# The first slot of a unit that takes filler matmuls: 5 or 10

**Profile.** The page is one execution under the profiler, slowest core; times in us unless marked ns, Lnnn a source line. Parts: engine busy times, 40 slices in busy tenths (PEclk is TensorE's granted clock), DMA queues, the critical chain, the costliest instruction groups (busy, mean ns, idle before and its releaser), DMA issues.

```text
span 2407.2 us, 28860 instructions; the slowest of 8 cores (2391.7 to 2407.2 us)
## 1 busy us (share of the span) xinstructions
PE 1683.9 (70%) x8793; PEld 625.3 (26%) x8793; DVE 660.7 (27%) x1515; ACT 1499.6 (62%) x1821; POOL 166.6 (7%) x324
## 2 busy tenths in 40 slices
PE   1358888888778654667764687888878884657774
PEld 1232232322223221123332132232322322112231
DVE  3441111122222231234554211111111113123554
ACT  3347877777667645536662477877777773555554
POOL 0000000000000100000000000001010100000000
PEclk9759999989899867788886799999999896779887
DMA  3320000001111031125553200000000002112443
GB/s 114 128 92 12 16 13 14 15 25 39 30 37 44 17 94 54 34 95 176 180 178 124 66 12 18 16 13 16 13 17 12 17 12 72 51 55 84 150 166 140
DMA packets 51592, 148.06 MB, mean 62 GB/s; under 512 B 14193, under 2 KB 15857, under 8 KB 51442
## 3 DMA queue, kind: packets, MB, share of 16 engines
q1 hardware_dynamic: 31986, 91.41, 12.0%
q0 software_dynamic: 19456, 54.81, 6.6%
HBM read 108.17 MB, written 33.82 MB: 59 GB/s over the span
## 4 chain that ended last, share of the span: by engine, by line
PE 43%; ACT 17%; DMA 13%; issue 12%; DVE 12%; DVEq 1%; ACTq 0%; SPq 0%; POOLq 0%; POOL 0%
PE psS L499 9%; DMA rbsb<-rrd 6%; ACT pt L509 5%; PE psO L520 4%; PE psM L423 4%; PE psM L520 4%; PE psM L454 3%; DMA rrd<-fbuf 3%; PE psO L525 3%; PE psM L525 3%; PE psO L454 3%; ACT fbuf L537 3%; PE psS L731 2%; ACT fbuf L539 2%; PE psO L423 2%
## 5 line engine op out<-in xcount | busy, mean ns | idle before, releaser
L509 ACT ACTIVATE pt<-psS 128x1024 bf16<-128x1024 f32 x1024 | 1030.0, 1023 | 536.1 <-PE psS L504 452.1
L504 PE MATMUL psS<-qf,kf 64*128 64x512 bf16 x1024 | 426.9, 417 | 0.0
L499 PE MATMUL psS<-qf,kf 64*128 64x512 bf16 x1024 | 426.8, 417 | 0.0
L520 PE MATMUL psM<-pt,vp 128*65 128x512 bf16 x512 | 210.9, 412 | 99.2 <-ACT pt L509 96.1
L520 PE MATMUL psO<-pt,vp 128*65 128x512 bf16 x512 | 213.2, 416 | 93.5 <-ACT pt L509 88.0
L262 PE MATMUL psO<-idn_s,wc 128*128 128x128 bf16 x464 | 60.9, 304 | 246.9 <-DVE wc L249 148.3
L499 PEld LDWEIGHTS psS<-qf,kf 64*128 64x128 bf16 x1024 | 95.6, 93 | 473.7 <-issue 473.6
L731 PE MATMUL psS<-slotB,lnxt 128*128 128x512 bf16 x512 | 158.3, 479 | 85.5 <-ACT lnxt L367 84.3
L525 PE MATMUL psO<-pt,vp 128*65 128x512 bf16 x512 | 213.0, 416 | 0.0
L525 PE MATMUL psM<-pt,vp 128*65 128x512 bf16 x512 | 209.7, 410 | 0.0
L454 PE MATMUL psM<-slotC,lnxt 128*128 128x128 bf16 x1152 | 107.1, 236 | 48.1 <-DVE kf L438 18.1
(11 more groups left out here) (111 smaller groups left out, 1841.1 us busy)
## 6 DMA issues: line engine op xcount, KB each, us to landing
xt<-x SPq DMA_DIRECT2D x64, 512.0 KB, 4.3
rbsb<-rrd POOLq DMA_DIRECT2D x128, 128.0 KB, 2.9
xp<-xt POOLq DMA_DIRECT2D x32, 512.0 KB, 3.5
xt<-xp SPq DMA_DIRECT2D x32, 512.0 KB, 3.6
out<-xt POOLq DMA_DIRECT2D x32, 512.0 KB, 2.9
wraw<-wu SPq DMA_DIRECT2D x16, 512.0 KB, 3.6
wraw<-wf SPq DMA_DIRECT2D x16, 512.0 KB, 3.7
fbuf<-x SPq DMA_DIRECT2D x16, 512.0 KB, 5.3
```

The lines of the kernel that those rows point to most:

```text
L499: p.op("pe", lambda e: e.matmul(psS[sp][:, 0:512], kf[par][0:64, kc * 128:(kc + 1) * 128], qf[par][0:64, q0:q0 + 512], start=True, stop=Tr ...
L504: p.op("pe", lambda e: e.matmul(psS[sp][:, 512:1024], kf[par][64:128, kc * 128:(kc + 1) * 128], qf[par][64:128, q0:q0 + 512], start=True, ...
L509: p.op("act", lambda e: e.activation(pt[sp][:, :], psS[sp][:, :], AF.Exp, scale=SCALE), reads=[PSS[sp]], writes=[f"pt{sp}"], tag=f"u{uidx} ...
L520: p.op("pe", lambda e: e.matmul(psA[0:65, 0:512], vp[par][:, kc * 130:kc * 130 + 65], pt[sp][:, 0:512], start=(kc == 0), stop=(kc == KCN - 1),
```

**Starting point.**

| | us |
|---|---|
| median of 2 runs | 2416.19 (2414.08 to 2418.31) |
| profiled execution, its time | 2408.72 |
| profiled execution, span of the slowest core | 2407.2 |
| PE busy | 1683.9 (70%) |
| ACT busy | 1499.6 (62%) |
| DVE busy | 660.7 (27%) |
| exp of the scores, 1024 times | 1030.0 |

**Reference program.**

```python
# x: [16, 2048, 1024] f32, 16 heads of 64
def attn(x):
    keys = x @ triu(Wk).T; queries = x @ tril(Wq).T; values = x @ Wv.T
    att = softmax(einsum('bqhs,bkhs->bhqk', queries, keys) / 8)
    return einsum('bhqk,bkhs->bqhs', att, values).reshape(b, t, e) @ Wu.T + bu
def ffn(x):
    return x @ weight.T + x.reshape(*x.shape[:-1], 16, 64).sum(-2) @ disha
x = x + layernorm(attn(layernorm(x)))
x = x + layernorm(ffn(layernorm(x)))
```

**Change tried.**

`FILL_START` goes from 5 to 10. The thunks that a unit has are spread evenly over its slots from this one on: over 6 slots instead of 11. The work and its order within the fillers are the same.

```diff
             for u, grp in enumerate(proj_thunks(fc + 1, b, host_ps=host)):
                 fillers[u0 + u] = grp
-        FILL_START = 5
+        FILL_START = 10
         emit_s_pair(b, 0, 0)
         for g in range(NU * KCN):
             uidx, kc = divmod(g, KCN)
             ...
             rem = fillers[uidx]
             if rem and kc >= FILL_START:
                 npop = -(-len(rem) // (KCN - kc))
                 for _ in range(min(npop, len(rem))):
                     rem.pop(0)()
             emit_av(b, uidx, kc)
```

**Effect.** The edit cost 3.0% of the run time.

| | before | after |
|---|---|---|
| median, us | 2418.21 (10 runs) | 2488.97 (11 runs) |
| ratio to before | | 1.0295 (1.0267 to 1.0322) |
| profiled execution, us | 2408.72 | 2500.06 |
| spans of the cores, us | 2391.7 to 2407.2 | 2463.3 to 2498.5 |
| core 2: span, granted clock | 2407.2, 0.856 | 2474.5, 0.883 |

The kernel is 2.95% slower, about 71 us.

What follows compares the result with a forecast made beforehand. Filled slots were taken as bound by TensorE, unfilled ones at full clock by ScalarE. Terms -57 + 45 + 81 + 14 - 36 = +47 us took 2416 to about 2465 us, range 2420 to 2505.

Steps and rivals of the forecast that it cites:

- The wait on the normalization goes away: First filler's wait for the previous unit's normalization, which reads the same PSUM tile, is removed: -57 us in four places.
- Slots 5 to 9 run at ScalarE's pace and at the full clock: Unfilled slots 5 to 9: bound by ScalarE's exp, 1.13 us a slot, with TensorE at 2.4 GHz even without fillers.
- The price of that pace, +45 us: Five slots go from TensorE's to ScalarE's pace: about 1.1 us in 28 value units, half that in 28 query/key units.
- The 0.91 us that the forecast left to a slot's own four matmuls: Filled value unit: TensorE time per slot for the slot's own four matmuls, besides fillers and one 0.9 us wait.
- The copies between filler matmuls, +81 us in the value units: Four of six slots in value units: TensorE waits about 0.72 us per PSUM copy, 2.9 us a unit, +81 us.
- The copy waits of before, 36 us, go away: Waits on PSUM copies in the kernel before, in all units, were to vanish: -36 us.
- +14 and -21: Query and key units: +14 us for one new 1 us copy wait in half of them; -21, their share of the -36.
- The way it could have ended faster: Strongest alternative: copies stay hidden, only -57 and +45 count, about 2405 us; no own chance, within 2% had 0.43.

**Why the prediction was right, and which term was off.**

**The main cause.** Fillers are projection matmuls that are put between the attention's own, in pieces: in a value unit a piece (thunk) is four matmuls, or a VectorE copy of a finished block out of PSUM. The change packs the 24 pieces of a value unit into 6 slots instead of 11, four to a slot. In four of the six a copy then stands between filler matmuls of the same slot, and since the program tracks the PSUM tile as one piece, TensorE stops for it. A slot with such a copy takes 2.3 us; one with twelve filler matmuls and no wait takes 1.53. The difference, 0.77 us in 4 slots of 28 units, is 86 us. With only the tracking and the order of the blocks changed, so that matmuls into one bank go on while the other bank is copied, the changed kernel fell from 1.0295 of the kernel before to 0.9957: 3.4 points, about 82 us. The direction and the range were right for this reason: about 2465 us was forecast, within 2420 to 2505, and 2488.97 measured. Without the stops the packing costs nothing in sum, as the kernels tracked by bank show: 2406.2 us with the first slot at 5, 2406.3 with it at 10.

**Why a bank.** The Trainium skill, page "PSUM — Partial Sum Buffer", section "PSUM bank collisions raise a hardware error", says that TensorE's writes and another engine's accesses to PSUM have to be kept apart by bank and quadrant of partitions, not by address. By that rule the whole-tile wait is needed when the next block lies in the bank being copied and not when it lies in the other. The trace agrees with the second half: while a 0.29 us copy read the one bank, matmuls into the other followed each other without a gap. No run here overlapped the two in one bank.

**The wait on the normalization goes away.** Right, to the row: 57.3 us of waits in the kernel before, none after. The forecast took 57 us for it. The kernel with the first slot at 7 has 2.7 us of it left and takes 2369.05 us, 47 us less than before; it also pays for two slots at the slower pace and for about 10 us more of q and k copy waits, so the saving is hardly less than the rows say, and may be more.

**Slots 5 to 9 run at ScalarE's pace and at the full clock.** Right in the main. Over the value units of core 2 the exps of these slots end 1.11 to 1.22 us apart on average, where 1.13 was forecast. The clock drops to half in the first slots of most units, not of each as the forecast had it: in 38 of 54 units on core 2. It is back at 2.4 GHz before any filler comes, though in one unit looked at only in slot 7, so that the exps of slots 5 to 7 are 1.53 us apart (granted clock 0.66 over the unfilled stretch, 1.00 over the filled one). The Trainium skill, page "TensorE: Matmul & The Clock Gate", section "What's actually happening", says that the throttled state is the default and that activity releases it; the trace agrees, and the units' own matmuls were enough.

**The price of that pace, +45 us.** It wasn't measured by itself, but what was measured fits. With the value units' copies tracked by bank, moving the first slot from 5 to 10 changed the time by nothing (2406.2 and 2406.3 us). The forecast's +45 for the pace and -57 for the normalization, with the 17 us by which the q and k copy waits grew between these two kernels (22.1 to 39.5 us on core 3), make +5. The 0.91 us that the forecast left to a slot's own four matmuls can't be worked out from the row it names, which has 5.4 us of busy time for 63 matmuls; it needs about 0.05 us for each. The slots measured later bear this out: eight filler matmuls take 1.31 us, twelve 1.53, so 0.055 each and 0.87 us for the slot's own.

**The copies between filler matmuls, +81 us in the value units.** Right in place and nearly in size: 0.72 us each was forecast, about 0.77 found. In all the forecast for the v units was +31 for the pace, +81, -32 for the normalization and -15 for copy waits of before, +65; core 2 of the traces shows +61.2, cores 0 to 3 show 59 to 68.

**The copy waits of before, 36 us, go away.** Wrong, and this is the term that left the forecast 24 us short. 15 of the 36 us belong to the v units, where the rows of before are part of what the new waits replace. The other 21 belong to the q and k units, and there the waits don't go away: they grow to 41.6 us, in 86 waits where 45 stood. The forecast had +14 and -21, a net of -7, where the rows show +20. The units say the same: -18.5 us was forecast for the q and k units in all, and on core 2 they grew by 6.9, a difference of 25. The reasoning looked only at slots with matmuls after a copy of the same slot's work. But a 512-column copy takes 0.69 us, and a slot that begins with one also makes its matmuls wait, for a few tenths (0.26 us in a k unit of core 2). With the first slot at 10 in the q and k units alone the kernel took 2428.8 us, 12 us above the kernel before; the forecast's terms for these units (+14 for the pace, +14, -21, and -25.5 for the normalization) give -18.5. Put +20 in place of +14 and -21, and they give +8.5.

**The way it could have ended faster**, about 2405 us if the copies stayed hidden behind the pipeline, didn't come true in the changed kernel. With the value copies made to hide, by bank, the kernel took 2406.3 us. That the two numbers agree so well is in part luck: tracking by bank takes 10 us off with the first slot left at 5 too, and the q and k copy waits, which were to stay hidden, grew by 17.

**What to carry to other kernels.**

When independent work is packed into fewer slots, count what stands between its own pieces: a copy that hid behind two or three pieces a slot becomes a stop in the middle of the slot at four. Choose the number of pieces a slot so that each copy falls behind the last matmul that needs it, or let successive blocks alternate between banks and track the tile by bank. Let such work start late enough for the wait on what used the buffer before to be over, and not so late that copies fall between the pieces of a slot: of the three starts tried, slots 5, 7 and 10 gave 2416, 2369 and 2489 us. And when a term of a forecast says that waits go away, look for the places where the change makes new ones of the same kind.

**What the runs showed that was not expected.**

The first slot at 7 gives 1.94% (ratio 0.9787 to 0.9826) with one number changed: 2369.05 us. So the waits on the normalization, up to 3.9 us at one place of a unit, cost more than spreading the fillers over eleven slots gains.

The granted clock has a third level besides half and full, 0.81. In the profiled execution of the changed kernel each core of the second die is at it for most of a stretch of 350 us: cores 4 and 5 from 417 to 767 us of their spans, cores 6 and 7 from 1717 to 2067. Cores 0 to 3 are never at it. Windows of core 6, columns as above:

```profile
1396.00:1700.00 304.00, 234.11 (x1278) 79.91 (x1282) 46.93 (x97) 218.98 (x219) 24.69 (x48) 0.97 0.05 14
1700.00:1950.00 250.00, 203.66 (x944) 63.27 (x950) 36.34 (x72) 173.58 (x172) 20.56 (x40) 0.80 0.05 14
...
1800.00:1850.00 50.00, 40.03 (x171) 11.81 (x173) 7.99 (x13) 36.01 (x36) 4.11 (x8) 0.81 0.05 14
```

the second stretch on core 2:

```profile
1700.00:1950.00 250.00, 195.02 (x1048) 65.21 (x1048) 38.61 (x80) 180.97 (x181) 20.56 (x40) 0.95 0.05 14
```

and the earlier stretch on core 4, where core 2 has 0.95:

```profile
400.00:750.00 350.00, 287.23 (x1350) 90.18 (x1348) 69.24 (x127) 238.56 (x236) 26.73 (x52) 0.80 0.09 25
```

From 1700 to 1950 us core 6 got through 944 matmuls where core 2 got through 1048. Cores 4 to 7 took 2493.5 to 2498.5 us and cores 0 to 3 took 2463.3 to 2479.5, which fits the 2500.06 us of this execution against a median of 2488.97, and is why the slowest core isn't the one to compare. The profiled execution of the kernel tracked by bank with the first slot at 10 has the level on all eight cores and took 2428.45 us against a median of 2406.3; the other four profiled executions don't have it. What brings it on no run shows.
